# The last joins of the first edge stream: from Pool's accumulating DMAs to TensorE's products

### What is the reference?

```python
H   = jnp.einsum('ni,rio->nro', x, W)                    # a row for each node and relation
msg = H[src, etypes]                                     # one gathered row for each edge
agg = jax.ops.segment_sum(msg, dst, num_segments=N)      # added up by target node
x   = x + agg + x @ loop_weight + bias
...
x   = x + moe(layernorm(x))     # 6 experts of 3 layers, two chosen for each node
...                             # then edge attention, a feed-forward layer, 8 experts
```

### Which lines change?

One constant goes from 50 to NG - 1, which is 78. All that depends on it is shown below it.

```diff
-JOINED_FROM = 50
+JOINED_FROM = NG - 1
```

### What does the profiler show before the change?

One profiled execution on the slowest core, in us unless ns is written; L12 is line 12 of the kernel. 1 busy time (PEld: TensorE's weight loads), 2 busy tenths in 40 slices (PEclk: granted clock), 3 DMA queues, 4 the chain that ended last, 5 costly groups with the idle time before them and its releaser, 6 DMA issues.

```text
span 1749.0 us, 23723 instructions
## 1 busy us (share of the span) xinstructions
PE 1514.7 (87%) x6795; PEld 1017.9 (58%) x6795; DVE 1029.0 (59%) x2542; ACT 616.1 (35%) x1534; POOL 776.0 (44%) x738
## 2 busy tenths in 40 slices
PE   5999656999999999999347799898989889899996
PEld 2555213655556777778223367676667667676685
DVE  5533233235344555554369778787878887797332
ACT  3211001332233344344022344444545444445431
POOL 1100465655555677710268665564737364550000
PEclk9999656989999999999655589999999999999998
DMA  7447445445565656631477884665656565651100
GB/s 252 172 168 239 141 120 139 128 124 163 163 183 149 203 143 192 186 95 41 129 231 222 250 263 143 171 177 162 185 151 189 145 186 160 172 157 37 31 2 13
DMA packets 191573, 270.07 MB, mean 154 GB/s; under 512 B 28295, under 2 KB 156035, under 8 KB 188867
## 3 DMA queue, kind: packets, MB, share of 16 engines
q1 hardware_dynamic: 148419, 144.77, 26.7%
q0 software_dynamic: 43008, 123.61, 25.1%
HBM read 196.22 MB, written 72.06 MB: 153 GB/s over the span
## 4 chain that ended last, share of the span: by engine, by line
PE 26%; DVE 8%; issue 6%; SPq 5%; DMA 3%; ACT 1%; POOL 1%; another core or an unknown queue 0%; DVEq 0%; POOLq 0%
PE att_psR L2441 7%; PE att_psR L2414 5%; PE att_psG L2301 3%; PE att_psR L2399 3%; PE att_psR L2390 2%; DMA att_eft<-in_eft 2%; PE att_psE L2284 2%; PE att_psQ L2276 1%; SPq L2449 1%; DVE att_acc L2105 1%; DVE att_kv L1910 1%; SPq L2459 1%; DVE att_S L1921 1%; DVE att_kv L1997 1%; PE att_psR L2433 1%
## 5 line engine op out<-in xcount | busy, mean ns | idle before, releaser
L1890 POOL DMA_INDIRECT att_kv<-table_kv,g_srcI x314 | 366.9, 1169 | 247.9 <-issue 184.7
L1149 POOL DMA_INDIRECT ex_hg<-table_h,z_idx x314 | 313.4, 998 | 196.8 <-PE ex_psG L1466 95.4
L2414 PE MATMUL att_psR<-att_t,g_mw 128*128 128x256 f32 (+1 forms) x640 | 160.7, 398 | 0.0
L2441 PE MATMUL att_psR<-g_mw,att_h 128*128 128x256 f32 x640 | 157.2, 390 | 1.0 <-ACT att_h L2259 1.0
L751 PE MATMUL tab_psH<-e_u,tab_xT 128*128 128x512 f32 x320 | 142.7, 599 | 4.2 <-DVE e_u L532 4.1
L1882 POOL DMA_DIRECT2D table_o<-att_part x59 | 54.0, 915 | 198.6 <-DVE att_part L2009 104.0
L1466 PE MATMUL ex_psG<-ex_hg,ex_oh 128*42 128x256 f32 x628 | 136.0, 435 | 6.9 <-issue 5.2
L2414 PEld LDWEIGHTS att_psR<-att_t,g_mw 128*128 128x128 f32 x640 | 124.8, 205 | 17.7 <-issue 1.4
L2441 PEld LDWEIGHTS att_psR<-g_mw,att_h 128*128 128x128 f32 x640 | 120.9, 194 | 21.4 <-ACT att_h L2259 3.9
L1387 ACT ACTIVATE ex_h<-ex_psH,g_cols 128x256 f32<-128x256 f32 (+1 forms) x240 | 97.5, 465 | 97.9 <-PE ex_psH L1488 74.3
L1215 DVE TENSOR_TENSOR ex_part<-ex_psG,ex_odd 42x256 f32<-42x256 f32 x79 | 32.5, 412 | 164.9 <-ACT ex_odd L1400 116.4
(11 more groups left out here) (308 smaller groups left out, 2617.5 us busy)
## 6 DMA issues: line engine op xcount, KB each, us to landing
table_h<-tab_hs SPq DMA_DIRECT2D x20, 1024.0 KB, 4.0
att_eft<-in_eft SPq DMA_DIRECT2D x158, 64.0 KB
ex_db<-table_dst SPq DMA_DIRECT2D x79, 126.0 KB
table_ohT<-ex_ohT SPq DMA_DIRECT2D x79, 126.0 KB
att_ohT<-table_ohT SPq DMA_DIRECT2D x79, 126.0 KB
table_oh<-ex_oh SPq DMA_DIRECT2D x79, 84.0 KB
att_oh<-table_oh SPq DMA_DIRECT2D x79, 84.0 KB
table_kv<-ex_qkv SPq DMA_DIRECT2D x10, 512.0 KB
```

The lines of the kernel that those rows point to most:

```text
L1149: nc.gpsimd.indirect_dma_start(hg[:, t % RING0, :], None, d.h[:, :], bass.IndirectOffsetOnAxis(ap=g.idx0[:, t:t + 1], axis=0)).then_inc(go ...
L1890: nc.gpsimd.indirect_dma_start(kv[:, t % (RINGC * TP), H:H + 2 * D], None, d.kv[:, :], bass.IndirectOffsetOnAxis(ap=g.srcI[:, t:t + 1], ax ...
L2414: ins = nc.tensor.matmul(out[:, c * CB:c * CB + used(b)], g.mw1[:, e, k, c * P:(c + 1) * P], t3[:, k, 0:used(b)], start=(k == 0), stop=(k ...
L2441: ins = nc.tensor.matmul(out[:, q * D:(q + 1) * D], h1[:, n % 3, k, q * P:(q + 1) * P], g.mw2[:, e, k, :], start=(k == 0), stop=(k == DK - 1))
```

### How fast was the old version?

| what | value |
|---|---|
| median of 3 executions | 1745.04 us (1744.98 to 1748.8) |
| the profiled execution | 1750.56 us, span 1749.0 us |
| PE busy over the span | 1514.7 us (87%) |
| DVE, ACT, POOL busy | 1029.0 us, 616.1 us, 776.0 us |
| Pool's accumulating joins (L1144) | 29, first issued at 573.4 us, last at 766.9 us |
| products of follow and part (L1464) | 98 records for 49 groups, first at 208.9 us, last at 561.3 us |

### What did the forecast say?

The prediction took TensorE as the bound, busy for 210.6 of 214 us where groups 50 to 78 lie. It summed 1745 + 30 - 2 = 1773 us, between 1766 and 1778 us.

### Faster or slower?

New time over old: 1.0179, so slower.

| | before | after |
|---|---|---|
| median | 1748.63 us (1740.53 to 1754.92) | 1777.29 us (1770.78 to 1795.36) |
| median of all executions on record | 1748.63 us (the same ten) | 1780.0 us (twelve) |
| ratio, from all executions | | 1.0179, 95% interval 1.0145 to 1.0213 |
| the profiled execution | 1750.56 us, span 1749.0 us | 1787.09 us, span 1785.5 us |

The change makes the kernel 31.4 us slower by all executions on record, and 28.7 us by the ten of the first row (the median of before stood at 1745.04 us when only three executions were known).

What follows compares the result with a forecast made beforehand.

Steps and rivals of the forecast that it cites:

- main term: TensorE in groups 50 to 77: follow adds 1.08 us to each of 28 groups, 30.2 us in all.
- the term that was taken off: TensorE from 561 to 775 us: earlier sums may close some 2 us of its 3.4 us of idle time.
- its base: Whole kernel before the change: 1745 us, the time from which the sum starts.
- The reason given for the 1.08 us: TensorE, groups with follow: the third pair is follow beside tile 3, tile 2 runs alone; two full products more, 1.08 us.
- That the joins cost and gave nothing: Pool: removing 28 of 29 joins and their waits frees nothing, as none shows as a wait of TensorE.

### Why was the prediction right in its main term and wrong beside it?

**The main cause is TensorE's added work.** The prediction said that TensorE is full where the groups 50 to 77 lie, that the product of `follow` costs it 1.08 us in each of these 28 groups, and that all of this, 30.2 us, moves the end. The traces bear it out: TensorE's products of a group went from 1.00 to 2.07 us, the starts of groups 50 and 77 moved apart by 29.2 us, which is 27 x 1.08, and the last block of the experts began 32.1 us later, 1.9 us of which were there ahead of group 50. The kernel became 31.4 us slower by all executions on record (ratio 1.0179). With the change made and joins kept as well, into a row that nothing reads, the kernel took 1.0188 of the time of before: the product's work suffices for the whole loss.

**The sum went wrong at the term that was taken off, and at its base.** What the sum rests on, a full TensorE and the price of a whole group, held, but two terms of the sum of 1773 us were mis-sized. The prediction took 2 us off for idle time that earlier sums might close. None was closed: TensorE idled 3.4 of 214 us there before and 4.0 of 244 us after. The base of 1745 us came from three executions, and ten have a median of 1748.6 us, 3.6 us more. With that base and nothing taken off the sum is 1748.6 + 30.2 = 1778.8 us. All twelve executions on record have a median of 1780.0 us, and they lie between 1770.8 and 1795.4 us. The range of the prediction ended at 1778 us, below that median and in the midst of these executions: the two terms together are 5.6 us short, more than the 5 us that the range left above the sum. That ten of the twelve have a median of 1777.3 us, just inside the range, is luck.

**The reason given for the 1.08 us was wrong.** The prediction said that follow, put between tile 3 and tile 2 of a group, runs beside tile 3 and only tile 2 runs alone. That would make three products one after the other; the records show four: tiles 0 and 1 share 0.48 us, then come tile 3, follow and tile 2 with 0.52, 0.52 and 0.56 us. Only the price read from whole groups kept the sum from this error. With follow between two whole pairs a group took 1.65 us, and with follow as a product of 128 rows and 42 columns, like the tiles', it did start together with tile 3 and a group took 1.42 us; 128 rows with one column changed nothing (2.08 us). The Trainium skill, "TensorEngine Tiling (Array Packing)", Key Properties, says that different tiles of the array work independently, but that a change of the tiling mode, not only of the tile, drains TensorE. The traces agree as far as they go: products of 42 columns at partitions 0 and 64 start within 0.01 us of each other, and one of a single column starts only 0.5 us behind its neighbour; that a change of the mode is what parts them is not shown.

**That the joins cost and gave nothing was half right.** The prediction took their removal for free, as no wait of TensorE hung on them. With the joins left out and no product added, so that the shared rows are not added at all, the kernel lost 15 us (1.0085), and with joins into an unread row it was back at 1.0009. So the missing joins cost the time. The joins stood between every four of Pool's gathers. Without them Pool issues eight or twelve in one run, TensorE's signals reach VectorE and ScalarE up to 5.5 us late, and TensorE waits for their answers. Whether the joins help by their time on Pool, their waits or their transfers is open: a Pool instruction of 1.47 us in their place brought signals in time, but only about half of the loss back (1.0036). In the change this loss does not add to the work: with such joins put back it was as slow (1.0188 against 1.0179). Late signals are there in the change too (up to 3.6 us, behind four of its five runs of eight gathers), but its TensorE hardly idles behind them (2.5 us from group 50 to group 77, and 1.9 us before). That the longer groups leave the other engines the time to catch up fits this; it was not tested by itself. It would also explain why a shorter group did not pay at once: follow between whole pairs saved 0.42 us in each of 28 groups, 12 us, but the kernel took 1.0153 until a Pool instruction of 0.49 us stood between the gathers (1.0108); the intervals of the two ratios overlap.

### What carries over to other kernels?

Read the price of a piece from the start of one whole piece to the start of the next in a full stretch, not from its parts: a product that splits a pair costs two. Where products run in pairs at different partitions, give an added one the same shape or put it between whole pairs; here that cut TensorE's time of a group from 2.07 us to 1.42 and 1.65 us, though the kernel's time did not fall by it alone. An instruction that TensorE does not wait for may still set the pace of its own queue; before it is taken out, look at what then runs back to back, and give the range the width of a base known from few executions.

### What did the runs show of the hardware?

- Behind eight or more gathers that Pool issues back to back (one each 1.25 us), TensorE's signals came up to 5.5 us after its records, several within half a microsecond, while VectorE's and ScalarE's signals were in time (none over 1 us late in the kernel before and in the one without joins and follow). With a join between every four gathers this was not seen (at most 1.1 us in three kernels). With a Pool instruction of 0.49 us there it was still seen (6.4 us), and with one of 1.47 us it was not (1.2 us). Whether TensorE's signals were held up or its products finished later than the records say could not be told from the trace.
- Within an idle stretch of TensorE of 4.85 us the granted clock fell to 0.50, the lower of its two levels (1.2 GHz), and stayed there for 6.8 us; eight records of the projection took 5.46 us there, and 2.82 us at the full clock.
